# Context features rounded per batch inside the loop, both context attentions in one pipeline, second and third norm in halves

## The edit

The rounding of the features before the img layer is done batch by batch, after each of the four waves of maxima in passes 4 and 5, and an img unit waits for its own batch alone. In the residual of the first attention the bias is added to x ahead, in one operation. The second and third norm are done in two halves of four batches; ScalarE normalises the first four batches and two of the last four, VectorE the other two; transposes and router scores go by halves too, and the maximum of the transposed tokens by quarters. The two context attentions are one pipeline of 16 steps: the query of the second is formed batch by batch, the factor of 1/16 is moved into the keys, and the maximum of the result is taken batch by batch.

```diff
+        def add_out(dve, g):
+
+            a, b = g // B, g % B
+            dve.wait_ge(S["bpv_mm"], g + 1)
             dst = fT[:, :, b * N:(b + 1) * N]
-            dve.scalar_tensor_tensor(dst, psum[5 + b % 2][:, None, 0:N].to_broadcast([P, 2, N]), v_scale[:, a:a + 1], dst,
+            dve.scalar_tensor_tensor(dst, psum[5 + g % 2][:, None, 0:N].to_broadcast([P, 2, N]), v_scale[:, a:a + 1], dst,
                                      ALU.mult, ALU.add).then_inc(S["f_done"], 1)
...
+            def gather_stats(b0, b1):
+
+                for b in range(b0, b1):
+                    ins = dve.bn_aggr(mv[:, b, :], stats[:, b, :])
+                return ins
+
+            def half_variance(h):
+
+                bs = slice(4 * h, 4 * h + 4)
+                dve.tensor_scalar(var[:, bs], mv[:, bs, 1], EPS, None, ALU.add).then_inc(S["ln_var"], 1)
+
+            def half_shift(k, h):
+
+                bs = slice(4 * h, 4 * h + 4)
+                dve.wait_ge(S["ln_std"], 2 * (k - 1) + h)
+                link(dve.reciprocal(rstd[:, bs], std[:, bs]))
+                dve.scalar_tensor_tensor(var[:, bs], mv[:, bs, 0], -1.0, rstd[:, bs], ALU.mult, ALU.mult)\
+                    .then_inc(S["ln_shift"], 1)
+                if h == 1:
+                    for b in (4, 5):
+                        dve.tensor_scalar(xn[:, b, :], x[:, b, :], mv[:, b, 0:1], rstd[:, b:b + 1],
+                                          ALU.subtract, ALU.mult).then_inc(S["ln_out"], 1)
...
+                    if n in (4, 5):
+                        b = 4 * (n - 4) + w
+                        quantise(qc[:, :, b], ctx_a[:, :, b], ctx_a[:, :, b], 4).then_inc(S["requantised"], 1)
+                        if b == B - 1:
+                            dve.wait_ge(S["requantised"], B)
+                            dve.sem_inc(S["quantised"], 1)
...
                 if n == 3:
                     dve.wait_ge(S["y_out_a"], TOTAL[TOP_SPREAD] + 1)
                     scale_of(2, 4, ("img",))
-                    quantise(qc[:, :, 0:4], ctx_a[:, :, 0:4], ctx_a[:, :, 0:4], 4)
-                if n == 4:
-                    quantise(qc[:, :, 4:8], ctx_a[:, :, 4:8], ctx_a[:, :, 4:8], 4).then_inc(S["quantised"], 1)
...
-            for b in range(B + 1):
-                if b < B:
-                    dve.wait_ge(S["y0_mm"], b + 1)
-                    link(dve.tensor_tensor(tmp256[:, b % 2, :], psum[b % 4][0:N, 0:D], rows[0:N, 256:512],
-                                           ALU.add))
-                    dve.scalar_tensor_tensor(x[:, b, :], tmp256[:, b % 2, :], tg[0:N, 0:1], x[:, b, :],
-                                             ALU.mult, ALU.add).then_inc(S["x1_done"], 1)
-                if b >= 1:
-                    dve.wait_ge(S["x1_done"], b)
-                    ins = token_stats(b - 1)
-            layernorm(2, ins)
-
-
-            dve.wait_ge(S["logit_mm"], 1)
+            link(dve.scalar_tensor_tensor(x[:, :, :], rows[0:N, None, 256:512].to_broadcast([N, B, D]), tg[0:N, 0:1],
+                                          x[:, :, :], ALU.mult, ALU.add))
+            for b in range(B):
+                dve.wait_ge(S["y0_mm"], b + 1)
+                dve.scalar_tensor_tensor(x[:, b, :], psum[b % 4][0:N, 0:D], tg[0:N, 0:1], x[:, b, :],
+                                         ALU.mult, ALU.add).then_inc(S["x1_done"], 1)
+                dve.wait_ge(S["x1_done"], b + 1)
+                ins = token_stats(b)
+                if b == 3:
+                    link(ins)
+                    link(gather_stats(0, 4))
+                    half_variance(0)
+                    half_shift(2, 0)
+                if b == 6:
+                    link(ins)
+                    gather_stats(4, 7)
+            link(ins)
+            link(gather_stats(7, 8))
+            half_variance(1)
+            half_shift(2, 1)
...
-            layernorm(3, ins)
+                if b == 4:
+                    link(ins)
+                    link(gather_stats(0, 4))
+                    half_variance(0)
+                if b == 5:
+                    half_shift(3, 0)
+                if b == 7:
+                    link(ins)
+                    gather_stats(4, 7)
+            link(ins)
+            link(gather_stats(7, 8))
+            half_variance(1)
+            half_shift(3, 1)
...
-            dve.wait_ge(S["xT_ready"], 12)
-            dve.tensor_reduce(scol[:, 12:13], xT[:, :, :], AX.XY, ALU.max, apply_absolute_value=True)\
-                .then_inc(S["max_part"], 1)
+            for n in range(4):
+                half, kk = n // 2, n % 2
+                dve.wait_ge(S["xT_ready"], 9 + n)
+                ins = dve.tensor_reduce(umax[:, n:n + 1], xT[:, kk, half * HT:(half + 1) * HT], AX.X, ALU.max,
+                                        apply_absolute_value=True)
+            link(ins)
+            dve.tensor_reduce(scol[:, 12:13], umax[:, 0:4], AX.X, ALU.max).then_inc(S["max_part"], 1)
             scale_of(4, 12, ("txt",))
             quantise(qx.rearrange("p k t -> p (k t)"), xT[:, :, :].rearrange("p k t -> p (k t)"), q_tmp, 12)\
                 .then_inc(S["quantised"], 1)
-            for a in range(2):
-                if a == 0:
-                    dve.wait_ge(S["txt_out"], 4)
-                else:
-                    dve.wait_ge(S["f_done"], B)
-                link(dve.tensor_tensor(fsum, fT[:, 0, :], fT[:, 1, :], ALU.add))
-                dve.tensor_scalar(fsum, fsum, 1.0 / 16.0, None, ALU.mult).then_inc(S["fsum_done"], 1)
-                for n in range(B + 4):
-                    if n < B:
-                        dve.wait_ge(S["bs_mm"], B * a + n + 1)
-                        dve.tensor_reduce(nmax[:, 0, n:n + 1], psum[(B * a + n) % 3][0:N, 0:M], AX.X, ALU.max,
-                                          negate=True).then_inc(S["bmax"], 1)
-                    if 1 <= n <= B:
-                        b = n - 1
-                        dve.wait_ge(S["bexp"], B * a + b + 1)
-                        link(dve.reciprocal(r_a[:, b:b + 1], psums[:, 0, b:b + 1]))
-                        dve.tensor_scalar(bprobs[(B * a + b) % 3], bprobs[(B * a + b) % 3], r_a[:, b:b + 1], None, ALU.mult)\
-                            .then_inc(S["bnorm"], 1)
-                    if n >= 4:
-                        add_out(dve, a, n - 4)
-            dve.wait_ge(S["f_done"], 2 * B)
-            dve.tensor_reduce(umax[:, 0:1], fT, AX.XY, ALU.max, apply_absolute_value=True)
-            link(dve.tensor_reduce(umax[:, 1:2], avg[:, :, :], AX.XY, ALU.max, apply_absolute_value=True))
-            dve.tensor_tensor(scol[:, 16:17], umax[:, 0:1], umax[:, 1:2], ALU.max).then_inc(S["max_part"], 1)
+            dve.wait_ge(S["txt_out"], 4)
+            dve.tensor_tensor(fsum, fT[:, 0, :], fT[:, 1, :], ALU.add).then_inc(S["fsum_done"], 1)
+
+            def token_sum(b):
+
+                dve.wait_ge(S["f_done"], b + 1)
+                at_b = slice(b * N, (b + 1) * N)
+                dve.tensor_tensor(fsum[:, at_b], fT[:, 0, at_b], fT[:, 1, at_b], ALU.add).then_inc(S["fsum_done"], 1)
+
+            def token_maximum(b):
+
+                dve.wait_ge(S["f_done"], B + b + 1)
+                return dve.tensor_reduce(umax[:, b:b + 1], fT[:, :, b * N:(b + 1) * N], AX.XY, ALU.max,
+                                         apply_absolute_value=True)
+
+            dve.tensor_reduce(umax[:, B:B + 1], avg[:, :, :], AX.XY, ALU.max, apply_absolute_value=True)
+            for n in range(2 * B + 5):
+                if n < 2 * B:
+                    dve.wait_ge(S["bs_mm"], n + 1)
+                    dve.tensor_reduce(nmax[:, 0, n:n + 1], psum[n % 3][0:N, 0:M], AX.X, ALU.max,
+                                      negate=True).then_inc(S["bmax"], 1)
+                if 1 <= n <= 2 * B:
+                    g = n - 1
+                    dve.wait_ge(S["bexp"], g + 1)
+                    link(dve.reciprocal(recip[:, g:g + 1], psums[:, 0, g:g + 1]))
+                    dve.tensor_scalar(bprobs[g % 3], bprobs[g % 3], recip[:, g:g + 1], None, ALU.mult)\
+                        .then_inc(S["bnorm"], 1)
+                if 4 <= n < 2 * B + 4:
+                    add_out(dve, n - 4)
+                if n >= 5:
+                    g = n - 5
+                    if g < B:
+                        token_sum(g)
+                    else:
+                        ins = token_maximum(g - B)
+            link(ins)
+            dve.tensor_reduce(scol[:, 16:17], umax[:, 0:B + 1], AX.X, ALU.max).then_inc(S["max_part"], 1)
             scale_of(5, 16, ("f1",))
...
+            def layernorm_by_halves(k):
+
+                for h in range(2):
+                    bs = slice(4 * h, 4 * h + 4)
+                    act.wait_ge(S["ln_var"], 2 * (k - 1) + h)
+                    act.activation(std[:, bs], var[:, bs], ACT.Sqrt).then_inc(S["ln_std"], 1)
+                    act.wait_ge(S["ln_shift"], 2 * (k - 2) + h + 1)
+                    for b in range(4) if h == 0 else (6, 7):
```

(237 more changed lines are left out.)

15 lines of the change are left out of this document (6 added, 9 removed).

## The program it belongs to

```python
x = x + tanh(g_xattn[0]) * L0_xattn(layernorm(x), ctx)   # 16 heads, then relu MLP
x = x + tanh(g_ffn[0]) * L0_ffn(layernorm(x))            # top-1 of 8 experts
x = x + tanh(g_xattn[1]) * L1_xattn(layernorm(x), ctx)
x = x + tanh(g_ffn[1]) * L1_ffn(layernorm(x))

def bitnet_linear(x, W, b):
    w_scale = max(mean(abs(W)), 1e-5)
    qW = sign(W) * (abs(W) > 0.5 * w_scale)
    i_scale = max(max(abs(x)), 1e-8) / 127     # over the whole tensor
    qx = clip(round(x / i_scale), -128, 127)
    return qx @ qW.T * (w_scale * i_scale) + b

# L1_xattn: context through two bitnet layers (d2v, then img), queries through txt;
# its two attentions (att0, att1; 8 batches each) follow one another: the tokens' features,
# summed over the two halves, are the query of the first, and what it adds changes
# the query of the second.
```

## Where the time went without the edit

| | |
|---|---|
| median of 3 runs | 686.98 us (686.89 to 687.26) |
| profiled execution | 684.84 us, span 683.0 us |
| PE busy | 608.0 us (89%) |
| DVE busy | 329.1 us (48%) |
| ACT busy | 210.6 us (31%) |
| chain that ended last | PE 81%, DVE 11%, ACT 4%, issue 2% |

### Its profile

How to read it: one execution, slowest core, us unless ns; L and a number is a source line. 1 busy time by engine, 2 the same in 40 slices (tenths; PEclk the granted TensorE clock), 3 DMA queues, 4 the chain that set the end, 5 groups by cost and what they waited for, 6 DMA issues and landing times.

```text
span 683.0 us, 9223 instructions
## 1 busy us (share of the span) xinstructions
PE 608.0 (89%) x3603; PEld 395.8 (58%) x3603; DVE 329.1 (48%) x752; ACT 210.6 (31%) x494; POOL 70.8 (10%) x69
## 2 busy tenths in 40 slices
PE   6989999789988798999996388787499999999997
PEld 4755444344555577999995255545255555555654
DVE  3786766565755741122122655569735223222542
ACT  2553656435643053211213153363210001000100
POOL 0061000000007001322321000000100100000000
PEclk9999999888999969999999578978589999999999
DMA  8900000000005232999992000420072373220000
GB/s 198 323 7 16 1 2 1 1 2 2 1 9 199 86 124 82 308 359 344 331 351 68 0 0 1 149 67 1 11 228 79 103 290 92 94 92 24 0 24 25
DMA packets 25194, 69.93 MB, mean 102 GB/s; under 512 B 5142, under 2 KB 12918, under 8 KB 21318
## 3 DMA queue, kind: packets, MB, share of 16 engines
q1 hardware_dynamic: 21798, 58.16, 25.9%
q0 software_dynamic: 3360, 11.28, 4.9%
HBM read 64.62 MB, written 4.80 MB: 102 GB/s over the span
## 4 chain that ended last, share of the span: by engine, by line
PE 81%; DVE 11%; ACT 4%; issue 2%; DMA 1%; POOL 1%; SPq 0%; DVEq 0%; ACTq 0%; POOLq 0%
PE bank L1767 19%; PE bank L1366 12%; PE bank L1635 8%; PE bank L1648 7%; PE bank L1495 7%; PE bank L1803 6%; PE bank L1469 4%; PE bank L1513 3%; PE bank L1677 2%; PE bank L1694 2%; PE bank L1438 2%; PE bank L1501 1%; PE bank L1360 1%; ACT region L1284 1%; PE bank L1685 1%
## 5 line engine op out<-in xcount | busy, mean ns | idle before, releaser
L1767 PE MATMUL bank<-region,kvT 128*128 128x400 f32 x384 | 133.1, 508 | 0.3 <-DVE region L1011 0.3
L1767 PEld LDWEIGHTS bank<-region,kvT 128*128 128x128 f32 x384 | 73.7, 193 | 56.9 <-issue 4.1
L665 DVE TENSOR_REDUCE nmax<-bank 100x2 f32<-100x722 f32 x64 | 55.3, 905 | 26.2 <-PE bank L1469 25.7
L1017 DVE TENSOR_TENSOR region<-xT,stage 128x800 f32<-128x800 f32 x30 | 29.7, 992 | 74.4 <-PE bank L1767 74.3
L1635 PEld LDWEIGHTS bank<-stage,region 128*128 128x128 f32 x448 | 53.8, 197 | 1.4 <-issue 0.8
L1635 PE MATMUL bank<-stage,region 128*128 128x128 f32 x448 | 54.0, 280 | 0.5 <-ACT stage L1226 0.5
L1648 PE MATMUL bank<-region,stage 128*128 128x256 f32 x224 | 50.7, 379 | 0.0
L1648 PEld LDWEIGHTS bank<-region,stage 128*128 128x128 f32 x224 | 41.5, 190 | 5.1
L1803 PE MATMUL bank<-region,kvt 128*128 128x400 f32 x128 | 43.9, 500 | 0.0
L1495 PE MATMUL bank<-xT,kvt 64*121 64x400 f32 (+1 forms) x144 | 39.7, 555 | 1.5 <-ACT kvT L1205 0.6
L847 DVE TENSOR_SCALAR stage<-bank,stage 128x128 f32<-128x128 f32 x56 | 15.8, 344 | 50.5 <-PE bank L1635 50.5
(11 more groups left out here) (314 smaller groups left out, 899.5 us busy)
## 6 DMA issues: line engine op xcount, KB each, us to landing
region<-in_e_w SPq DMA_DIRECT2D x28, 1024.0 KB, 5.3
kvT<-in_p_qkv SPq DMA_DIRECT2D x32, 384.0 KB, 3.1
stage<-w_dram POOLq DMA_DIRECT2D x2, 1600.0 KB, 12.3
stage<-in_t_f SPq DMA_DIRECT2D x1, 2048.0 KB, 15.0
kvt<-in_p_o SPq DMA_DIRECT2D x1, 2048.0 KB, 9.7
stage<-in_e_b SPq DMA_DIRECT2D x14, 128.0 KB, 7.2
region<-in_ctxT SPq DMA_DIRECT2D x3, 541.5 KB, 14.8
stage<-w_dram POOLq DMA_DIRECT2D x1, 1200.0 KB, 9.2
```

What stands on the lines that cost most here:

```text
L665: dve.tensor_reduce(nmax[:, b % 2, at_h:at_h + 9:8], banks[0:N, bank:bank + 2, 0:M], AX.X, ALU.max, negate=True)\
L1017: dve.tensor_tensor(x_w[n % NW], xT[:, :, at_h], w_bc[h][:, None, e, :].to_broadcast([P, 2, HT]), ALU.mult).then_inc(S["xw_done"], 1)
L1767: ins = pe.matmul(psum[3 * h + j][:, 0:HT], p_w[n % NP][:, k, j * HE:(j + 1) * HE], x_w[n % NW][:, k, :], start=e == 0 and k == 0, stop=e ...
```

## Timing with the edit

New time over old: 0.9619, so faster.

The kernel after takes 659.87 us (658.65 to 660.75, 4 runs), the kernel before 686.93 us (684.48 to 687.26, 4 runs): a ratio of 0.9619, 95% interval 0.96 to 0.9637. The profiled execution of after took 658.99 us, its span 657.2 us; TensorE is busy 596.5 us of it (91%), VectorE 327.0, ScalarE 217.8. VectorE is busy for about as long as before (2.1 us less). Of the 25.8 us by which the span is shorter, TensorE is busy 11.5 us less and idle 14.3 us less.

What follows compares the result with a forecast made beforehand. TensorE, busy 89% of the span, was taken to wait for VectorE where the change acts; 8 + 5 + 3 + 7.5 = 23.5 us off 686.98 gives 663.5 us, range 656 to 671.

Steps and rivals of the forecast that it cites:

- The loop: Passes 3 to 5 of the first attention: rounding batch by batch spares TensorE's waits and slow clock, net 8 us.
- 6.8 of rounding: Loop: two rounding operations make 3.4 of the 4.30 us TensorE waits from 126.77 to 131.07; twice that, 6.8 us.
- 3 of clock: Loop: the slow clock after each stall, eight score matmuls in 2.34 instead of 0.80 us, costs about 3 us more.
- 3 for the work coming back: Loop: rounding returns as eight pieces of 0.9 us on VectorE, busy about 11 of 16 us; charged 3 us.
- one clock drop that stays: Loop: one of two clock drops remains, since the end of pass 3 still waits on ScalarE; no separate size given.
- The second norm: 16 transposes (4.04 us) and router (5.50 us) after the last token: half of both moves ahead, about 5 us.
- The third norm: Transposes (3.95 us) and a reduction of 1.83 us are halved and quartered: 3 us gained.
- The attentions: The two context attentions as one pipeline, with scaling dropped and maximum for one batch only: together 7.5 us gained.
- a second start of 5.7: Second attention takes 22.8 us; eight steps 2.14 us apart in one pipeline are 17.1, so 5.7 us goes.
- a scaling of 0.6: Context attentions: dropping the scaling operation gives 0.6 us.
- a maximum that shrinks by 1.3: End of the attentions: the 1.82 us maximum shrinks to one batch's, gaining 1.3 us.
- The forecast's way to a slower kernel: Roundings delay two passes' score maxima, TensorE idles at low clock, 20 us lost; ScalarE hand-overs: 690 us; slower 0.02.

## Afterwards

### Why the prediction was right in its total, and where its terms were off

The forecast was 663.5 us with a range of 656 to 671, and the kernel takes 659.87 us. The main cause is the change in the loop over the batches of the first attention. Rounding the context features four batches at a time had stopped TensorE twice, and each stop was followed by matmuls at half the clock; with the rounding taken batch by batch into the loop as the only change, the kernel went from 686.14 to 675.56 us, 10.6 of the 27.1 us.

- **The loop was put at 8 us, as 6.8 of rounding and 3 of clock, less 3 for the work coming back and less one clock drop that stays.** The mechanism was right, but the sum does not come out: these terms give at most 6.8 us, not 8. Two of them were mis-sized for certain. TensorE did not wait from 126.77 to 131.07 us, as the forecast has it: it still worked when the rounding began and waited 3.2 us there; both waits together were 5.5 us, not 6.8. The slow clock behind both stops cost about 5.4 us, as the two passes with the roundings became 10.9 us shorter; the forecast's 3 leave open whether they are meant for both or for each. And the charge for work coming back was not due: eight pieces of 0.59 and 0.54 us each (1.13 us, not the estimated 0.9) do come back on VectorE, but TensorE is busy 15.44 of the 15.45 us of the first of these passes all the same and waits 0.2 us in both. VectorE, at 12.74 us of that pass, had the room. That the clock counts by itself was shown by putting otherwise unused matmuls into the waits of the kernel before: in the second of the passes the stretch with the wait stayed 5.70 us long, and the matmuls behind it ran at 2.4 instead of mostly at 1.2 GHz, which shortened the pass from 22.02 to 19.17 us. The drop that the forecast let stay, ahead of the first rounding, occurs in some executions and not in others; in the profiled one with the loop's change alone it stayed, and the two passes became 8.7 us shorter. That the forecast's 8 us come near to this is luck, as its terms do not add up to them.
- **The second norm was put at 5 us.** Up to the router scores it gave 5.2 us (27.68 to 22.49). What the forecast left out is behind it: the first tile of the experts takes 3.83 instead of 5.46 us, at a granted clock of 1.00 instead of 0.70. With this norm put back whole, that tile took 5.46 us again and the time rose by 7.0 us.
- **The third norm was put at 3 us, by counting its transposes and its maximum as halved and quartered. This step failed.** With this norm put back whole the kernel took 660.03 us, no difference that can be measured. Only 1.25 us was left at the end of the stage, and 0.86 us of it was gone by the end of the attentions. What the trace shows of the reason is that the second half has to wait for the first: ScalarE takes its work in order, so the second half's square root came at 366.16 us, behind the first half's copies, 1.15 us after its variance was there. The Trainium skill ("TensorE: Matmul & The Clock Gate", section "Architectural detail: the array is 16× 32×32, not 1× 128×128") says that ScalarE and VectorE work strictly first in, first out; this order agrees. No kernel with another order was run, so how much of the missing gain this explains stays open.
- **The attentions were put at 7.5 us: a second start of 5.7, a scaling of 0.6, a maximum that shrinks by 1.3 (7.6 by these terms).** The mechanism was right: in the traces of before and after the stage went from 46.64 to 39.87 us, 6.8 us less, and steps come 2.14 us apart in either form, so the added token sums made no step longer. With two pipelines again the time rose by 7.4 us, but that is the middle between two runs near 665 and two near 669.5 us; that it meets the forecast to 0.1 us is chance.
- **The forecast's way to a slower kernel (the roundings delay the score maxima, and TensorE idles at the low clock) did not come about**; the granted clock is 1.00 through both passes.

Two terms too small (loop and second norm) outweighed one too large (third norm): by the medians the four parts come to 25.2 us, where the forecast had 23.5. The other 1.9 us up to the measured 27.1 are not put down to a part; the medians of the kernel before alone lie between 684.85 and 686.93 us.

### What to carry to other kernels

A stop of TensorE in mid-stream can cost about twice its length: here 5.5 us of waiting brought 10.6 us when it went, because the work behind each stop ran at 1.2 GHz. Before charging for work that moves into a loop, compare the busy time of the engine that receives it with the length of a pass; 12.7 of 15.5 us still cost nothing. When a stage is cut in halves, read on every engine that works in order where the second half's first step can start. In the third norm ScalarE came to it 1.15 us late, behind the first half's copies, and the halves gained nothing that can be measured. In the second norm ScalarE has the same order, but the tokens come more slowly (about 1.7 us apart instead of 0.7) and it had stood idle for 2.59 us when the second half's variance was ready; there the halves gained 7.0 us.

### What the runs showed that was not expected

- The clock falls at different places in executions of nearly the same code. At the end of the pass ahead of the first rounding, all seven profiled kernels have the same two waits on ScalarE, of 0.28 and 0.50 us. Behind them the granted clock was 0.50 from 125.5 to 131.0 us in the kernel with the loop's change alone, 0.50 from 125.0 to 131.0 us in the one with added matmuls and 0.70 from 125.4 to 131.0 us in the one with the second norm whole; in the profiles before and after it was 1.00 at that place. What decides it was not found.
- Runs of one kernel lie up to 4.8 us apart (678.57 to 683.33 us with the added matmuls). In the three shortest of these seven the mean granted clock was 0.930, in the others 0.923 to 0.925; where in the kernel the clock differed is known of one run only.
- Added matmuls held the clock at 1.00 across a wait for VectorE, where they fitted into it; where the clock had already fallen they ran on for 1.4 us after VectorE was done and won nothing.
